# A state-space layer and a ternary feed-forward layer: the absolute sums of 15 slices of the down weights move from ScalarE to VectorE, with new lane orders

## The diff under test

`on_act(wi, j)` says which engine sums slice j of matrix wi. It is now false for the first 19 slices of down as well: 15 of these 19 sums, those with j % 4 != 3, were on ScalarE, and all 19 are on VectorE. Before ScalarE writes into a new row of the tables of gate and up it now waits for its own reading of the parked slice that lay in that row. All five lane orders are new; they come from a calculation that uses the time of a matmul in the trace. The strings of TensorE, ScalarE, VectorE and GpSimd are replaced in the same way as the one shown and are left out.

```diff
--- before.py
+++ after.py
@@ -41,43 +41,43 @@
 
 
 ORDER_SP = (
-    "x2p5xpxp15xp3xp6xp2xp99op4xpop4xpopqpqpqpqpqpqpqxpqpqpqpqmpqopqpqpqpqx2pqpqpqpqpqpqpqpqxpqpqpqxq5xr1"
-    "9nr5or3xroxr5or2xrox2r8x3r8oxr2or3xr3oxr3or5xr16oxror3xr12or4or24"
+    "x2p5xpxp5xp9xp5xpxp107op3xp2op4qxpqpqpqpqopqpqpqpqpqpqpqpqxpqpqpqpqmopqpqpqpqxpqpqpqxpqpqxpq4xq2r4xr"
+    "15nr5or3xroxoxr8ox2r8x3r8oxr5or3xoxr3or5xr11or4xroxr16or4or24"
 )
...
@@ -137,8 +137,9 @@
 
 
 
+
 def on_act(wi, j):
-    return j % 4 != 3 and not parked(wi, j)
+    return j % 4 != 3 and not parked(wi, j) and (wi < 2 or j >= PARK)
 
 
 
@@ -707,6 +708,9 @@
                         yield
                     elif what == "P2":
                         h.wait_ge(g_mg, N2[i + 1])
+
+                        if wi < 2 and j % 4 == 0 and (wi == 0 or j > 0):
+                            h.wait_ge(a_sg, N2[PSEQ.index(("P2", 1, j // 4 + (7 if wi == 0 else -1)))] + 1)
                         if wi < 2:
                             o = (s_tg, s_tu)[wi][:, j // 4, (j % 4) * 1024:(j % 4 + 1) * 1024]
                         else:
```

More of the change, by code:

```diff
@@ L43 @@
 ORDER_SP = (
-    "x2p5xpxp15xp3xp6xp2xp99op4xpop4xpopqpqpqpqpqpqpqxpqpqpqpqmpqopqpqpqpqx2pqpqpqpqpqpqpqpqxpqpqpqxq5xr1"
-    "9nr5or3xroxr5or2xrox2r8x3r8oxr2or3xr3oxr3or5xr16oxror3xr12or4or24"
+    "x2p5xpxp5xp9xp5xpxp107op3xp2op4qxpqpqpqpqopqpqpqpqpqpqpqpqxpqpqpqpqmopqpqpqpqxpqpqpqxpqpqxpq4xq2r4xr"
+    "15nr5or3xroxoxr8ox2r8x3r8oxr5or3xoxr3or5xr11or4xroxr16or4or24"
 )
 ORDER_PE = (
-    "a4b4sb2sbsbsas3asapsabsb2s2bsb2sb2s2ps16cscs7dcs2g4sgpdgcsg6sg5sg8dagsg3sg8sgdgsg4sg3sg4ag2sasasbsbg"
-    "bgsbg2bsgbgbsbg3sg3sg4sg4sg11sg2sg2sg3csg4sg5sgdcgsg3sg5sg4sg3dgcg5sg3sg6sg2sdgcasg6sg4sg8sgsg3sg3sg"
@@ L50 @@
-    "3sagbab2dsab2gsbg3sg2sb2gsgbgbgsg4b2sgbg2sb2g2sbg3sg3sg4scgsg2sg3sg3cdcgsg4sg3sg2dgsg2sg3sg4sg3sg4sg"
-    "2cg2dgsg2sg2sg2sgsg3sg5sg3sgsg4sg7sgsg2sgsg2sg2sg2sgdgsgsg3sgsg5sg7sgsg2sgsgcsg2sgsg4sg3sg2dgcsgsg8s"
-    "g2sg2dgsg3sgsg4sg3sgsg5sg7sgsg2sgsg2sg2sg4sg3sgsg2cg4cg6dg9dg63"
+    "a4b2ab2sb2sasbsa2s2bspb2s3bsb2sb3s2ps18cscs5dcspg2sg4dcsgsg2sg4sg8sg3dg3sg2sg8sag3dg3sg3sagsgsgag3ag"
+    "bsbgbsgbgbsgbgbsgbg2sg3sg5sg5sg9sg2sg2sg3sgcgsg3sg5scdcsg2sg4sg3dcgsg3sg3dg7sg2sg2sg2sg3sgag3sg4sg6s"
@@ L53 @@
+    "g7sg2sg2sg4sgdab2sagsb2g2sag4sb2gsgb2gsb2g5sgb2sgbg2sb2g2sbg3sg2sg4sgcsgsg2sg4sg3cg3sdg2sg3sgsg3sg2d"
+    "gcsgsg4sg2sg3dgscg5sg2sg2sgsg2sg4sg3sdg3sgsg5sg6sg2sgsg2sgsg2sg2sg4sg3sgsg5cg2sg3sg2sg2sgsg4sg2dcsgs"
+    "g4sg2sg3dgsg6sg2sgsgsg2sg2sg2sg4sg3sgsg5sg6sgsg2sgsg3sgsg4sgcg9cdg15dg63"
 )
 ORDER_ACT = (
-    "a2p5apap2b2s2psbs2psbs2psbs2bs2psps2pspsypsps2psbs2psps2pbs2psaspsaps2ysasps2psasps2bs2psps2psbs2psy"
-    "sbs2p2sbsbs2bsbs2bs5ys6pspsps2psps2psps2psysps2psps2psp2spspsps2psp2sps2yps2p2sps2pspsp2s2psps2psps2"
@@ L57 @@
[L57 to L61, removed]
@@ L62 @@
-    "ys11fs6cs2ys4gs7ygs2ds4cs4t4s6ys3ds2fs8gs4ys7gs4tst3s5ys11fs4ys4gs9gyct2ct2dfgdgt4fg2t4ft4f"
+    "a2p5apap2bpbs2apsbs2pspbs2psps2psbs2psps2p2sasypsaspsaspsps2bs2psbs2bsps2psp2s2yps2psbs2psps2pbsbs2b"
+    "sbs2ybs2bs2bs8p4s2psps2ysps2ps3ps2psp2spspspsp2spysps4psps2ps2ps3ps2ps2ysps2ps3ps2ps2ps2ps3psysps2p2"
+    "spspspspspspspsp2spspspsypspspspspscspsp2spspscspsp2spspspsyp2s2psps2p2sps2pdsps2pscs3ps2yp2gs2psps2"
+    "pcdsps2psps2p2s2psgs2ypspsp3gs2p3sdsps4gs2pspspgs2yas2dps2ps2gs2p2spsps2aps2psystat3as3bs2bs2bs2bs2b"
@@ L63 @@
+    "s2bs2ybs2bs2fs4gs7gs2ys2t4s12fsystststcs2ts7fs2cs2ds2csys3gs2ds2cs4gs2ysdst4s12fs2ys4gs2as6gs3tsyt3s"
+    "11fs4gs2yasdsbs2bas4bs2bsas3gs2ybs2bs4bs2bsb2tstststs2bs2ybs2bs2bs2bs2bs2fs5gs2ys8cs6gs2ys3t3scsts2d"
+    "s9ys3fs4gs2ds4cs2ys6gs5dtcs2t2sts2ys14fs2ys2gs6ds7gs2ys3t4s12ys5fs9gs2ys9gs5t2csyst2s16fys4gs2ds4cs6"
+    "ys2gs4dst4s10ys9fs6ys2gs11gs2ys3tst3s14ys3fs8gsycgt2cdt2fgdgt4fg2t4ft4f"
 )
 ORDER_DVE = (
-    "a2pa2pa2sps5ps10ps5ps4as2ps3as2psps3p2s4ps6ps5pspsp2spspspsp2spspsp2spspspsp2spspsps2ps2ps18ps5ps5ps"
@@ L66 @@
[L66 to L70, removed]
+    "a2pa2pa2ps4ps2as4ps5ps2as4ps7pspsp2s3ps6ps4pspspsp2spspsp2spspspsp2spspsp2spspsps2p6s13psp2spspspsp2"
@@ new lines @@
+    "spspsp2spsps51cs5cs4ps5pds3eps3dspspsps3es2cg2s3ds2cs2gs2g2s5g2sgsg3s2eg2sgsg2s6adg2sgsg3s2eg2sgsg2s"
+    "4as2r2g2asgs3as4g3s5rs20fg2sgsg2s5g2sgsg3s13rs3fs2cs4ds3es4fs3cs3cds2g2eg3s4ds4eg2sgsg3s14as6fcgrgs2"
+    "gsg2s5dg2sgsg3s13es4a2g2s2fs2as2rs2gs3g2s5gs5gsgs3g3s2rs20fs2g2s2gs2g2s6cs6dg2sgs2g3s2es2cs2rs4ds8fs"
+    "2es2g2s6cgs2g2s2ds4eg2sgs2g3s2cs2rs4ds13fs2es2g2s2gs2g2s9g2sgs2g3s2rs17fs9g2sgs2g2s8g2sgs2g3s2cs2rs4"
+    "ds10es2fs4g2s6cgs2g2s2ds4eg2sgs2g3s2rs19fs8g2sgs2g2s8g2s2gs2g3s2rs17fs8g2sg3cdg3eg3crdefg11rfg11rf2"
@@ L71 @@
 )
 ORDER_POOL = (
[L73 to L77, removed]
@@ L78 @@
-    "ds4vs4vsfas4vwcs3vs3dsvs4vs4vs4vs3fs3vas2vabs2bas2vsbs3vbsb2s3vs4vsbs2vsbsb2sbsvsb7s4vsbs2bsvbs2bs2v"
-    "bsws2bvsbsb2s3vs6b5fs3vs2vscs3ds2vs3vs2vs2cs4dsvs4vcs4vs3vds4vfs3vs4vs4vs4vscs5vs4vs4vsvs2ds4vfs3vs4"
-    "vs4vs4vs4vs4vs4vs4vs4vsfs5vs3vs2vs4vs32fs6cs6ds13cs4ds11fs40fs11cdcdf4"
+    "a5b2s4bs2b2svbs2b2s2vsas2bs2vbs2as2vas4vs3vs2b2s2vbs2b2s2vbs4vs3vsbs4vbs2bsbsvsbs2bsvbswsb2sbsvb2sbs"
+    "bs2vbsp5s2ps2vsps2vps3psvspspsp2svpspspsp2svpsbs3vpsps2ps2vps3vps2ps2vsps2ps2vsps2ps2ps2ps2vspspspsp"
@@ new lines @@
+    "vspspspspvspspspspvpspspspvsv2pspspspspspspspspspspspspvspspspspvs3v2scs3vds3vcs3dsvs2ps2vpsp2s2p2cs"
+    "3vps2vpsps2psvp2s2ps2psvp2ds2pcs2pvp3s2pwsvs4pspvdspsasvs3psvps2psaps2psvps2vsaps4vas3vs2bs2vbs2bs2v"
+    "bs2bs2vbs2bws2vb2s3bs3vb4svsb2fs4vs4vs4vs4vs3vs4fs2vscs3vds3vs4vfs3cs3vds2vcs2ws2vds4vs4vs4vs4vs4vas"
+    "4vs2fcs3vs3vs2ds2vs4vs4vs4vs4vsa2s2fs3vsbsvbsas2vsb2s4vs3bsvbs4vbs2b8s2vbsbsbs2vsbs2bsvbs3bsbsvws2b2"
+    "s2vs2bsvs3bs2b5s2vfs4vs4vcs6vds3vs3vscs6vs4vs3vsds2vfs3vs4vscs4vds4vs3vs2cs5vs4vs4vsvs2ds3vfs3vs4vs4"
@@ L81 @@
+    "vs4vs4vs4vs4vs4vs4vs4vfs2vs2vs21cs10ds8fs10cs4ds28fs42fs3cdcdf4"
 )
```

## The computation

```python
def _L0_attn_ref(x, Wd, bd, a_log, b_param, Wo, bo):
    delta = softplus(einsum('btd,ed->bte', x, Wd) + bd)
    a_pos = softplus(a_log) + 0.0001
    def step(state, inp):                      # state: [b, 1024, 16]
        x_t, delta_t = inp
        dt = delta_t[:, :, None]
        a_bar = exp(-dt * a_pos[None])
        state = a_bar * state + dt * b_param[None] * x_t[:, :, None]
        return (state, state.sum(-1))
    ...
    return einsum('btd,ed->bte', y, Wo) + bo

def _weight_quant(w):
    scale = 1.0 / clip(mean(abs(w)), 1e-05)
    return clip(round(w * scale), -1.0, 1.0) / scale
def _act_quant(x):
    scale = 127.0 / clip(max(abs(x), axis=-1, keepdims=True), 1e-05)
    return clip(round(x * scale), -128.0, 127.0) / scale
def _bitlinear(x, w):
    return einsum('bsi,oi->bso', _act_quant(x), _weight_quant(w))
def _L0_ffn_ref(x, w_gate, w_up, w_down):      # 1024 -> 4096 -> 1024
    return _bitlinear(silu(_bitlinear(x, w_gate)) * _bitlinear(x, w_up), w_down)

x = x + _layernorm(_L0_attn_ref(_layernorm(x), ...))
x = x + _layernorm(_L0_ffn_ref(_layernorm(x), ...))
```

## Baseline

| what | before |
|---|---|
| median of 3 runs | 1337.06 us (1336.45 to 1337.95) |
| profiled execution: time, span of the slowest core | 1338.78 us, 1337.3 us |
| spans of the 8 cores | 1323.8 to 1337.3 us |
| TensorE matmuls busy | 1015.7 us (76%) |
| VectorE busy | 1008.6 us (75%) |
| ScalarE busy | 896.9 us (67%) |
| GpSimd busy | 794.5 us (59%) |
| chain that ended last | PE 25%, DVE 25%, issue 18%, ACT 13%, POOL 8%, DMA 8% |

### Its profile

How to read it: one execution, slowest core, us unless ns; L and a number is a source line. 1 busy time by engine, 2 the same in 40 slices (tenths; PEclk the granted TensorE clock), 3 DMA queues, 4 the chain that set the end, 5 groups by cost and what they waited for, 6 DMA issues and landing times.

```text
span 1337.3 us, 21085 instructions; the slowest of 8 cores (1323.8 to 1337.3 us)
## 1 busy us (share of the span) xinstructions
PE 1015.7 (76%) x5049; PEld 473.5 (35%) x5094; DVE 1008.6 (75%) x1253; ACT 896.9 (67%) x1366; POOL 794.5 (59%) x1242
## 2 busy tenths in 40 slices
PE   0355523341498859999999869999999999999994
PEld 0112100010143324444444434444444444444442
DVE  1488998765889896888999976888887887863330
ACT  2699969998797799765666877566666656642221
POOL 2486589889887587666564757584653744523001
PEclk9975755575699979999999999999999999999998
DMA  8768976688959654574356206252450433405424
GB/s 170 262 204 267 303 186 189 192 264 281 315 173 254 197 176 162 96 215 164 99 129 183 64 17 173 49 189 75 116 138 17 148 101 89 142 17 158 142 92 129
DMA packets 64859, 211.88 MB, mean 158 GB/s; under 512 B 7137, under 2 KB 11617, under 8 KB 64482
## 3 DMA queue, kind: packets, MB, share of 16 engines
q1 hardware_dynamic: 56194, 189.57, 43.8%
q0 software_dynamic: 8544, 20.97, 10.2%
HBM read 201.07 MB, written 22.02 MB: 167 GB/s over the span
## 4 chain that ended last, share of the span: by engine, by line
PE 25%; DVE 25%; issue 18%; ACT 13%; POOL 8%; DMA 8%; DVEq 1%; POOLq 0%; ACTq 0%; SPq 0%
DVE s_s L823 15%; PE p_gu L550 12%; PE p_dn L588 7%; ACT p_ab L667 5%; POOL s_dun L1002 4%; DVE s_qs L907 2%; PE p_b L481 2%; DVE s_h L903 2%; DMA stg<-wgs 2%; PE p_y L494 2%; DMA s_w<-wdT 2%; ACT stg L705 2%; PE p_wo L514 1%; DVE s_bn L784 1%; ACT s_sg L730 1%
## 5 line engine op out<-in xcount | busy, mean ns | idle before, releaser
L823 DVE TENSOR_TENSOR_SCAN s_s<-p_ab,s_state,s_dun 128x512 bf16<-128x512 f32 (+1 forms) x512 | 492.3, 1003 | 77.5 <-ACT p_ab L667 41.6
L667 ACT ACTIVATE p_ab<-s_dl,s_nega 128x512 f32<-128x512 bf16 (+1 forms) x640 | 376.9, 599 | 223.3 <-DVE s_s L823 221.6
L1002 POOL TENSOR_SCALAR s_dun<-s_uT,s_bprm 128x512 f32<-128x512 bf16 (+1 forms) x512 | 299.9, 611 | 242.1 <-DVE s_s L823 240.2
L494 PE MATMUL p_y<-s_s,s_ident 128*128 128x512 bf16 (+1 forms) x612 | 164.9, 397 | 191.0 <-DVE s_s L823 183.3
L550 PE MATMUL p_gu<-s_tu,s_q1T 128*128 128x512 fp8e4 x1024 | 238.1, 385 | 19.9 <-ACT s_sg L730 11.3
L588 PE MATMUL p_dn<-s_td,s_h 128*128 128x512 fp8e4 x1024 | 234.0, 383 | 6.8 <-DMA s_td<-tdq 5.4
L550 PE MATMUL p_gu<-s_tg,s_q1T 128*128 128x512 fp8e4 x1024 | 231.6, 380 | 1.1 <-ACT s_q1T L696 0.8
L823 DVE TENSOR_TENSOR_SCAN s_s<-p_ab,s_dun 128x512 bf16<-128x512 f32 x128 | 150.8, 1213 | 29.1 <-ACT p_ab L667 19.3
L494 PEld LDWEIGHTS p_y<-s_s,s_ident 128*128 128x128 bf16 x640 | 62.0, 105 | 285.5 <-issue 254.2
L550 PEld LDWEIGHTS p_gu<-s_tu,s_q1T 128*128 128x128 bf16 x1024 | 99.4, 99 | 144.1 <-issue 35.4
L588 PEld LDWEIGHTS p_dn<-s_td,s_h 128*128 128x128 bf16 x1024 | 99.4, 98 | 123.4 <-issue 14.3
(11 more groups left out here) (87 smaller groups left out, 1111.1 us busy)
## 6 DMA issues: line engine op xcount, KB each, us to landing
s_td<-tdq SPq DMA_DIRECT2D x128, 512.0 KB, 5.0
stg<-wgs SPq DMA_DIRECT2D x64, 512.0 KB, 6.0
stg<-wdns SPq DMA_DIRECT2D x64, 512.0 KB, 6.3
s_x<-x SPq DMA_DIRECT2D x32, 512.0 KB, 5.3
stg<-wus SPq DMA_DIRECT2D x26, 512.0 KB, 5.9
out<-s_x SPq DMA_DIRECT2D x16, 512.0 KB, 5.4
out<-s_f POOLq DMA_DIRECT2D x16, 512.0 KB, 5.6
s_w<-wdT POOLq DMA_DIRECT2D x3, 2048.0 KB, 21.8
```

The lines of the kernel that those rows point to most:

```text
L494: i = h.matmul(p_y[:, 0:ln], s_ident[:], s_s[:, (4 * u + n) % 12, 0:ln], start=(u % 4 == 0 and n == 0), stop=(u % 4 == 3 and n == 3))
L667: h.activation(out=p_ab[:, k % 2, 0:LEN[q]], in_=s_dl[:, BUF[q], dc, OFF[q]:OFF[q] + LEN[q]], func=AF.Exp, scale=s_nega[:, k % 128:k % 128 ...
L823: h.tensor_tensor_scan(s_s[:, k % 12, 0:LEN[q]], p_ab[:, k % 2, 0:LEN[q]], s_dun[:, DUN_AT[k]:DUN_AT[k] + LEN[q]], s_state[:, k % 128:k % ...
L1002: h.tensor_scalar(s_dun[:, DUN_AT[k]:DUN_AT[k] + LEN[q]], du(q, dc), s_bprm[:, k % 128:k % 128 + 1], 1.0, ALU.mult, ALU.mult).then_inc(g_d ...
```

## Timing with the edit

Faster: a run takes 0.82% less time than it did.

The kernel after the change takes 1327.32 us (median of 4 executions, 1325.41 to 1427.0) beside 1337.51 us (1336.45 to 1340.65) of the kernel before: a ratio of 0.9918, interval 0.99 to 0.9937, which is 11 us less. An execution in which one die ran at a lower clock, such as the one of 1427.0 us, is left out of every ratio and of the medians of the kernel before in the four series of this study (1337.5, 1338.0, 1341.3 and 1338.9 us), but not out of the other medians. The forecast was 1330 us, 1316 to 1345.

A forecast was written before the change was run, and what follows sets the result against it. The prediction took ScalarE to set the pace where the change acts, and TensorE to be the bound from the first gate matmuls on. It summed 1337 - 4 (offload) - 3 (new order) = 1330 us, range 1316 to 1345.

The forecast's parts named there:

- ScalarE sets the pace where the sums stood, and VectorE has little room there: In 200:220 ScalarE has no free time, VectorE is busy 17.08 of 20 us, and the matmuls aren't what waits.
- the way to the other side: 17.9 us on VectorE delay second-chunk scans beyond what gaps absorb; TensorE gets sums late, 1346 us; chance of slower 0.28.
- Scans have to move behind the stretch and find room there: VectorE fills up, so a handful of scans move behind the stretch, into 17 us free in 260:280 and 320:340.
- What is shifted, 18.5 us off ScalarE and 17.9 us onto VectorE: Moving 15 sums of down takes 15 x 1.23 us from ScalarE and gives 15 x 1.19 us to VectorE.
- The offload brings 4 us to the first gate matmuls: Weights are loaded and rounded some 8 us earlier; busy DMA engines take part, and 4 us reach the first gate matmuls.
- The new order wins back some 3 us of the 19 us that TensorE is idle in 700:800: An order computed with truer matmul times may recover some 3 us of TensorE's 19 us idle in 700:800.

## Review

### Why the prediction was right

**The main cause.** The change is a move and a new order, and the gain is made by the two together, in the first half. With the new orders and the 15 sums left on ScalarE the kernel took 0.9953 of the time before (0.9937 to 0.9968); with the sums moved and the old orders kept, 1.003 (1.0007 to 1.0052); with both 0.9918 (0.99 to 0.9937). The new orders let the rounding of the weights go ahead of the scans, and the moved sums fill the room that this opens on VectorE: the 129th scan starts 11.2 us later than before, the last table of up is begun 13.4 us earlier, and the first activation of the feed-forward layer comes 11.0 us earlier (331.8 to 318.4 and 367.0 to 356.0 us, medians of the cores), behind 163 scans and not 172. The lead then stays: from the 316th scan, where both kernels have done the same work, to the end it takes 638.9 us before and 638.7 after. Joined at 687 us, where both orders have done the same work, the new order followed by the old one took 0.9926 (0.9899 to 0.9952) and the old one followed by the new one 0.9991 (0.9964 to 1.0019).

**ScalarE sets the pace where the sums stood, and VectorE has little room there: right.** With the sums moved in the old orders ScalarE fell from 58.88 to 43.29 us of the 60 us in 185:245 and VectorE rose from 52.26 to 59.35; ScalarE then waited 16.7 us for scans, and the tables came 6.7 us later. The prediction had named a full VectorE as the way to the other side, at 1346 us, with late scans as the cost; the run took 1344.46 us, 4 us more than before by its ratio, with the scans and the tables both some 7 us late.

**Scans have to move behind the stretch and find room there: right, but it was the orders that moved them.** The prediction adds a gain of 4 us for the moved sums and one of 3 us for the orders as if each stood alone. They don't: without the new orders the moved sums cost 4 us. With the sums back on ScalarE under the new orders VectorE was busy only 40.85 of these 60 us, and scan 128 was 18.4 us later than before. The moved sums fill a hole that the orders had opened. In 260:280 VectorE went from 9.24 to 14.23 us busy, in 320:340 from 13.54 to 18.17, and its waits for GpSimd's copies of the state in 180:345 fell from 16.4 to 3.2 us.

**What is shifted, 18.5 us off ScalarE and 17.9 us onto VectorE: a little large.** It took them from the durations, 1.23 us of ScalarE and 1.19 us of VectorE for each of the 15 sums. The durations add up to this, but neighbours overlap. On ScalarE before the change, an exponential, a sum and the next exponential (start us, us):

```profile
188.48 0.67 ACT L667 ACTIVATE p_ab<-s_dl,s_nega 128x512 f32<-128x512 bf16 x1
189.09 1.04 ACT L705 ACTIVATE stg<-stg 128x1024 f32<-128x1024 f32 x1
190.04 0.18 ACT L705 ACTIVATION_READ_ACCUMULATOR stg<-stg 128x1 f32 x1
190.16 0.69 ACT L667 ACTIVATE p_ab<-s_dl,s_nega 128x512 f32<-128x512 bf16 x1
```

From the start of the sum to the next piece it is 190.16 - 189.09 = 1.07 us, not 1.044 + 0.188 = 1.23. On VectorE after the change, sums and scans:

```profile
196.75 1.20 DVE L878 TENSOR_REDUCE s_acc<-stg 128x1 f32<-128x1024 f32 x1
197.86 1.22 DVE L827 TENSOR_TENSOR_SCAN s_s<-p_ab,s_dun 128x512 bf16<-128x512 f32 x1
198.99 2.32 DVE L878 TENSOR_REDUCE s_acc<-stg 128x1 f32<-128x1024 f32 x2
201.23 1.22 DVE L827 TENSOR_TENSOR_SCAN s_s<-p_ab,s_dun 128x512 bf16<-128x512 f32 x1
```

one sum takes 197.86 - 196.75 = 1.11 us of the engine, not 1.19. So 15 sums are 16.1 us on one and 16.7 us on the other where they stand this close. Over the whole span the durations of ScalarE's instructions added up fell by 18.2 us and those of VectorE rose by 17.3, as forecast; the busy times, in which an overlap counts once, changed by 10.3 and 15.1 us. (The Trainium skill, "ScalarE: Activation LUTs", section "What ACT_TABLE_LOAD costs", gives 186 ns + 0.833 ns an element for an activation with immediate scale and bias, with back-to-back ones overlapping by some 93 ns. For 1024 elements this is an estimate of 1039 ns, and the trace has a median of 1044. The overlaps in the rows above are 0.06 to 0.09 us.)

**The offload brings 4 us to the first gate matmuls: the right size in time, low in the trace.** With the new orders in both, the move takes the ratio from 0.9953 to 0.9918, a difference of 0.0035, and 0.0035 x 1337.5 = 4.7 us, with intervals that just touch. In the traces the move brings more: the last table is begun 7.1 us earlier, near the 8 us of the prediction, the first activation comes 7.5 us earlier (363.5 to 356.0) and the last one 6.5 us (1268.6 to 1262.1), in single executions of different series. The first gate matmuls start 7.5 us earlier too (353.4 to 345.9), so nothing of the tables' lead is lost on the way to them, where the prediction took off half for busy DMA engines.

**The new order wins back some 3 us of the 19 us that TensorE is idle in 700:800: the idle time was won back there, but no time of the kernel came of it, and this step failed.** As the median of the cores the idle time of that stretch fell from 18.0 to 15.1 us, and to 14.6 us with the old orders up to 687 us and the new ones from there. That last kernel took 0.9991 of the time before. Its interval (0.9964 to 1.0019) doesn't exclude 3 us, but in its trace the last activation of the feed-forward layer starts at 1272.8 us, beside 1272.0 before, in a series in which the kernel before ran 1.4 us slower. TensorE's idle time from the 316th scan to the end is 55.5 us before and 55.3 after the change, so what was saved in 700:800 was idle again later. The gain is made in the early part instead: with the new orders to 687 us and the old ones from there the kernel took 0.9926 of the time before, nearly the 0.9918 of the whole change. Of this the orders with the sums left on ScalarE are worth 0.0047 x 1337.5 = 6.3 us. The prediction took the orders for a fine adjustment of the late part, where TensorE's idle time is easy to see, and did not ask what they do to the scans in the early part. The total of 1330 us was near the 1327.32 us because this term, though wrong in its place, was too small by only 3 us; that is in part luck.

**What stays open.** Where the orders' own 6.3 us are made when the sums stay on ScalarE is less clear than for the whole change: in that trace the first activation is 3.5 us ahead of the kernel before, the 316th scan 0.7 us and the last activation 3.4 us (1268.6 beside 1272.0), in a series in which the kernel before ran 0.5 us slower. So the trace shows about half of the 6.3 us, most of it there at the first activation, and single executions don't place the rest. Nor is it settled how much of the whole lead needs the new order between 345 and 687 us. With the new order up to 345 us alone the gain was gone (0.9987, 0.9972 to 1.0002), since the old order then ran the put-off scans first; with the new order from 352 us on and late tables a part of it was there (0.9971, 0.9951 to 0.9991); a cut at 565 us left TensorE idle for want of scans just behind it. Orders computed anew for sums on ScalarE were not tried, so the 4.7 us are what the move is worth in orders made for it. That the truer matmul time made the new orders better, rather than the new place of the sums or the search itself, was not tried either.

### What to carry to other kernels

Moving work from a full engine to one that is nearly full pays only with an order that makes room for it: the same 15 sums cost 4 us with the order kept and brought about 5 us with the order redone. When engines run fixed orders, look for the long-slack work (here scans of later chunks) that can be put off so that the work that starts the bottleneck engine (here the weight tables) goes ahead, and keep it put off: early tables with the scans fetched back, or scans put off with late tables, brought little or nothing. Less idle time of the bottleneck engine in one stretch is no gain until the idle time from there to the end has fallen too. To find where an order earns its gain, join the old and the new one at a point where both have done the same pieces on every engine; a join elsewhere can fetch back what was put off, and then measures the seam.

### What the runs showed of the hardware

- With the orders cut at 565 us TensorE's granted clock was at its lower level, 0.50 (1.2 GHz), from 565.6 to 582.7 us, where the engine was busy 9.03 of 17.10 us; it fell inside a gap of 4.46 us in which TensorE waited for scans. Four state sums took 1.86 us there. In the kernel after, which was busy 15.18 of 18.00 us at 565:583 with a clock of 1.00, they took 1.02 us.

```profile
565.60:582.70 17.10, 9.03 (x21) 2.83 (x22) 16.90 (x17) 11.42 (x16) 10.46 (x20) 0.50 0.17 68
568.53 1.86 PE L495 MATMUL p_y<-s_s,s_ident 128*128 128x512 bf16 x4 [4.46 <-DVE s_s L827]
```

```profile
565.00:583.00 18.00, 15.18 (x83) 6.93 (x80) 14.92 (x18) 13.50 (x18) 13.11 (x20) 1.00 0.62 169
566.32 1.02 PE L495 MATMUL p_y<-s_s,s_ident 128*128 128x512 bf16 x4 [1.06 <-DVE s_s L827]
```

- The same kernel before had medians of 1337.5, 1338.0, 1341.3 and 1338.9 us in four series, up to 0.3% apart, a third of the effect studied here. Only ratios within a series could tell the parts apart.
- Two short instructions of one engine cost less together than their durations say, by 0.06 to 0.09 us at each border on ScalarE and 0.09 us on VectorE (1.20 us long, 1.11 us apart).
